# Another order of TensorE's work in a latent attention core

**Profiler page.** One profiled execution on the slowest core, in us unless ns is written; L12 is line 12 of the kernel. 1 busy time (PEld: TensorE's weight loads), 2 busy tenths in 40 slices (PEclk: granted clock), 3 DMA queues, 4 the chain that ended last, 5 costly groups with the idle time before them and its releaser, 6 DMA issues. The chain is left out here.

```text
span 5206.3 us, 69477 instructions
## 1 busy us (share of the span) xinstructions
PE 4230.2 (81%) x20468; PEld 2007.7 (39%) x20468; DVE 2901.7 (56%) x6454; ACT 2382.6 (46%) x4625; POOL 1406.0 (27%) x1234
## 2 busy tenths in 40 slices
PE   7679665675789986689599799999997978579986
PEld 5323354574432236423244333333335634312223
DVE  4458374006668841367500178787873256478876
ACT  4447241232337753246233245555551246349993
POOL 3112151221200111312000078787881212200001
PEclk9779887797879988789699899999998989679998
DMA  8555202440453426444233412121211065734321
GB/s 296 146 113 118 62 10 34 162 136 15 154 156 76 97 69 262 138 136 106 96 153 153 151 57 66 61 69 61 69 41 44 13 189 118 257 96 111 99 68 36
DMA packets 461223, 559.20 MB, mean 107 GB/s; under 512 B 80804, under 2 KB 363925, under 8 KB 448453
## 3 DMA queue, kind: packets, MB, share of 16 engines
q1 hardware_dynamic: 453440, 520.11, 33.5%
q0 software_dynamic: 6384, 32.61, 2.0%
q10 hardware_dynamic: 1068, 2.66, 0.2%
HBM read 340.80 MB, written 200.54 MB: 104 GB/s over the span
## 5 line engine op out<-in xcount | busy, mean ns | idle before, releaser
L1193 POOL TENSOR_TENSOR lc_totals<-lc_totals,lc_weights 128x1024 f32<-128x1024 f32 (+1 forms) x320 | 622.5, 1945 | 165.8 <-DVE lc_totals L1142 135.3
L1102 ACT ACTIVATE lc_weights<-ps 128x1024 f32<-128x1024 f32 x384 | 393.5, 1025 | 439.7 <-PE ps L1019 426.6
L1123 DVE TENSOR_REDUCE lc_part_max<-ps 128x2 f32<-128x1024 f32 x384 | 466.1, 1214 | 199.4 <-PE ps L999 197.8
L1019 PE MATMUL ps<-lc_q,lc_k 64*128 64x512 f32 x1536 | 395.2, 593 | 0.0
L1029 PE MATMUL ps<-lc_weights,lc_v 128*64 128x512 f32 x1536 | 371.7, 605 | 0.0
L734 DVE TENSOR_REDUCE l1x_core_part_max<-ps 128x1 f32<-128x512 f32 x512 | 316.8, 681 | 84.2 <-PE ps L558 78.2
L730 DVE CUSTOM_DVE_ANT_0 l3x_core_unused<-ps,l3x_core_mask_q 128x512 f32<-128x512 f32 x512 | 330.5, 686 | 6.9 <-DVE l3x_core_row_max L738 4.9
L693 ACT ACTIVATE l3x_core_weights<-ps 128x512 f32<-128x512 f32 x512 | 328.0, 695 | 6.6 <-PE ps L626 6.3
L189 ACT ACTIVATE proj_value<-ps 128x512 f32<-128x512 f32 (+2 forms) x352 | 180.2, 519 | 320.1 <-PE ps L159 272.6
L693 ACT ACTIVATE l1x_core_weights<-ps 128x512 f32<-128x512 f32 x512 | 266.3, 602 | 89.0 <-PE ps L626 88.8
L676 ACT ACTIVATE ps<-l3x_core_mask_k 128x512 f32<-128x512 f32 x384 | 271.0, 706 | 29.3 <-DMA l3x_core_mask_k<-in_mask_k 29.3
(11 more groups left out here) (467 smaller groups left out, 8814.7 us busy)
## 6 DMA issues: line engine op xcount, KB each, us to landing
cf_w<-in_L1f_w SPq DMA_DIRECT2D x32, 1024.0 KB, 7.2
values<-proj_value SPq DMA_DIRECT2D x112, 256.0 KB, 3.2
latent_k<-proj_value SPq DMA_DIRECT2D x96, 256.0 KB, 2.0
latent_values<-proj_value SPq DMA_DIRECT2D x96, 256.0 KB, 2.0
lc_k<-latent_k SPq DMA_DIRECT2D x32, 768.0 KB, 6.4
lc_v<-latent_values SPq DMA_DIRECT2D x32, 768.0 KB, 5.0
k_parts<-proj_parts SPq DMA_DIRECT2D x56, 384.0 KB, 2.6
q_parts<-proj_parts SPq DMA_DIRECT2D x40, 384.0 KB, 2.9
```

What stands on the lines that cost most here:

```text
L1019: mm = nc.tensor.matmul(out[j], k_tile[g % RING][strip(j), i * P:(i + 1) * P], q_tile[g % RING][strip(j), :], start=False, stop=True)
L1102: nc.scalar.activation(weights[:, i % TILES, :, :], k.ps[:, B0 + (i % 2) * HEADS:B0 + (i % 2 + 1) * HEADS, 0:nq], ACT.Exp, scale=scale).th ...
L1123: nc.vector.reduce_max(own, k.ps[:, A0:A0 + HEADS, :], AX).then_inc(a_taken, 1)
L1193: nc.gpsimd.tensor_tensor(total, total, own, ALU.add).then_inc(added_by_pool, 1)
```

**Old kernel.**

| what | value |
|---|---|
| time, median of 3 runs | 5208.15 us (5204.34 to 5211.82) |
| the profiled execution's own time | 5208.15 us |
| its span in the profile | 5206.3 us |
| PE busy in the span | 4230.2 us (81%) |
| DVE busy | 2901.7 us (56%) |
| ACT busy | 2382.6 us (46%) |
| POOL busy | 1406.0 us (27%) |
| line 1102, ACT, exponentials of the core, x384 | 393.5 us, mean 1025 ns |
| line 1123, DVE, maxima of pass A, x384 | 466.1 us, mean 1214 ns |
| line 1193, POOL, sums of weights, x320 | 622.5 us, mean 1945 ns |
| line 1019, PE, f32 scores, x1536 | 395.2 us, mean 593 ns |
| line 1029, PE, product with the values, x1536 | 371.7 us, mean 605 ns |

**Computes.**

```python
# heads, dim_head = 16, 64; scale = dim_head ** -0.5
x = layer_norm(x, ln_m_g, ln_m_b)            # 1024 context rows
lat = layer_norm(latents, ln_l_g, ln_l_b)    # 512 rows
q = lat @ Wq
kv = jnp.concatenate([x, lat], axis=1) @ Wkv
k, v = jnp.split(kv, 2, axis=-1)
q, k, v = (split_heads(q), split_heads(k), split_heads(v))
dots = jnp.einsum('bhid,bhjd->bhij', q, k) * scale
attn = jax.nn.softmax(dots, axis=-1)
out = jnp.einsum('bhij,bhjd->bhid', attn, v)
out = out.transpose(0, 2, 1, 3).reshape(b, m, heads * dim_head)
return out @ Wout
```

**Change tried.** TensorE's order within a group changes. Before, the loop takes two tiles at a time: scores, scores, pass A, then the values of the two tiles before, then pass A. After, it takes one tile at a time: scores and pass A at every tile, and after those of an even tile the values of the two tiles before. The two tiles' values thus stand between the scores of an even tile and those of the next odd tile. `AHEAD` falls from 4 to 3, in all engines: pass A runs one product less ahead, and the transpose of the maxima (`turn`) and their negation (`negate`) stand at tile 9 instead of tile 8. Number, shape and operands of the instructions stay the same.

```diff
-    NP, AHEAD = len(PAIRS), 4
+    NP, AHEAD = len(PAIRS), 3
...
             def group(b, g):
                 last, following = later(b, g, -1), later(b, g, 1)
-                for i in range(0, nkt, 2):
+                for i in range(nkt):
                     scores(b, g, i)
-                    scores(b, g, i + 1)
-                    beside_values, beside_scores = pair_at(b, g, i), pair_at(b, g, i + 1)
-                    if exists(*beside_values[:2]):
-                        pass_a(*beside_values)
+                    pair = pair_at(b, g, i)
+                    if exists(*pair[:2]):
+                        pass_a(*pair)
+                    if i == 0 and exists(*last):
+                        weigh(*last, nkt - 2)
+                        weigh(*last, nkt - 1)
+                    elif i % 2 == 0 and i:
+                        weigh(b, g, i - 2)
+                        weigh(b, g, i - 1)
+                    if i == 2 and exists(*last):
+                        spread(*last, at(b, g, 1, 1))
                     if i == nkt - AHEAD and exists(*following):
                         turn(*following)
-                    if i:
-                        weigh(b, g, i - 2)
-                        weigh(b, g, i - 1)
-                    elif exists(*last):
-                        weigh(*last, nkt - 2)
-                        weigh(*last, nkt - 1)
-                    if i == 2 and exists(*last):
-                        spread(*last, at(b, g, 1, 1))
-                    if exists(*beside_scores[:2]):
-                        pass_a(*beside_scores)
```

**Estimate beforehand.** The prediction took TensorE as the bound of the attention core. Bank waits of 3.0 us and a row wait of about 1.5 us, 4.5 us in some 30 groups, add 135 us: 5343 us, range 5285 to 5405 us.

**Outcome.** Run time went up by 1.4%.

| | before | after |
|---|---|---|
| median | 5208.93 us (4 runs) | 5283.24 us (4 runs) |
| lowest to highest | 5204.34 to 5211.82 us | 5279.83 to 5288.88 us |
| span of the profiled execution | 5206.3 us | 5283.5 us |
| ratio, 95% interval | | 1.0145 (1.0133 to 1.0157) |

What follows compares the result with a forecast made beforehand.

Steps and rivals of the forecast that it cites:

- That TensorE is the bound of this stage: In the latent attention core, some 913 us of the span, TensorE is the bound, busy 225.69 of 230 us.
- That an uneven distance on one pair of PSUM banks makes TensorE wait: Products of pass A come 3.2 and 1.3 us apart instead of about 2.3; the short distance lacks 0.5 us.
- The size of that wait: Between products of pass A: closest distance 1.8 us, and 0.6 us of wait a round with VectorE's other work.
- The term of 3.0 us for five rounds: Waits of pass A on its banks: 0.6 us for each of about 5 rounds of a group, 3.0 us.
- The wait for the row: At each group's start, the first scores wait about 1.5 us for the negated maxima, turned at tile 9.
- The sum: Both waits together: 4.5 us in each of some 30 groups, 135 us, giving 5343 us.
- the low end of its range: 5285 us: in the attention groups, only waits of 0.35 us and rows that land early.
- The way to the other side: Early release and no 0.1 us gap before values give back 19 us over 192 rounds: 5189 us; faster had chance 0.04.

**Why the prediction had the direction right and the size wrong.**

**The cause.** The kernel took 74 us more because TensorE, full before, now waits in every group (two heads of one batch, 32 in all) at two places. The larger is VectorE's reduction between two products of pass A, the bf16 products whose maxima VectorE takes, that now stand too close together: TensorE waits 0.41 us at four places of a group, and at a fifth the transpose of the maxima fills most of that time. The smaller is the row of negated maxima at the start of the next group, 0.74 us. With the reduction halved and the lead of pass A back at four products both waits are gone: the new order took 5200.3 us, and the old order, with the same halved reduction, 5193.7 us. Of the 72 us that the new order costs at that lead with whole reductions, 7 us are left. The two waits are thus shown as the cause of nearly all of the loss.

**That TensorE is the bound of this stage** held. It was busy 225.69 of 230 us before and 215.80 after, and a group grew from 28.75 to 31.22 us.

**That an uneven distance on one pair of PSUM banks makes TensorE wait** held, and is the main part. The reductions begin 0.42 us after the product and last 1.23 us. The next product follows at 1.70 us, where the order would have it at 1.29. With the new order and the old lead of four products the kernel took 5278.8 us, so this part alone makes nearly the whole loss; with the reductions halved, in the new order, a round of two tiles went back from 4.98 to 4.55 us.

**The size of that wait was the step that failed.** The prediction took 1.8 us as the closest distance between two products of pass A and then 0.6 us of wait a round, since VectorE's additions and reciprocals would push some reductions further. The release took 0.05 us instead of the 0.1 assumed, and the additions and reciprocals cost nothing, as they fell into the long distance of 3.3 us: in a group read from the trace the rounds are 4.97 to 4.99 us, whether a reciprocal stands in them or not. The term of 3.0 us for five rounds measured 5 x 0.43 = 2.15 us, and less still, since the transpose of the maxima, 0.2 us of TensorE's time before, now falls into one of these waits: 1.95 us.

**The wait for the row** was foreseen with the right mechanism, but forecast at 1.5 us, and it measured 0.74: the second term that was too large. The row landed 3.60 us after it was ready; the prediction had only an upper bound of 4.4 us, the distance to scores that were not waiting, and took "little less than that". A distance to work that was not waiting bounds a latency, and does not measure it. The row was also ready earlier, 2.34 us after the product of pass A beside tile 9 instead of 2.9, in good part because VectorE's subtraction, the last step before the transfers, took 0.28 us where it had taken 0.69. On the other side TensorE's work up to the scores lasted 5.20 us instead of 5.6: 2.34 + 3.60 - 5.20 = 0.74.

**The sum**: 1.95 + 0.74 is 2.7 us in the group read from the trace and 2.47 us in the mean of 31, against 4.5 forecast. The forecast of 5343 us stood 60 us too high and the low end of its range, 5285 us, lay 2 us above the measured 5283.24 us. That low end, with waits of 0.35 us and an early row, comes to 2.6 us in each of 30 groups, close to what happened; it was meant as the extreme, and the kernel landed on it because both terms were smaller at once. At 1.45% the loss is also under the 2% of a clear slowdown, for which the prediction gave 0.93.

**The way to the other side**, by which reductions released early and a closed gap of 0.1 us ahead of the products with the values would make the kernel faster, did not come about. The reductions held the products back, and the gap is the same in both orders (0.31 us from pass A to values against 0.21 to 0.22 us between products of one kind). It goes with the change of shape between the products. A kernel with the values of one tile behind each product of pass A, which made this change 12 times in a group instead of 6, had no bank waits and still took 5242.1 us, as going over and back costs about 0.24 us.

**What was not foreseen** is that the two parts of the change cost together little more than either alone. The shorter lead alone, in the old order, took 5278.7 us, by a wait of 1.53 us for the row and one of about 0.9 us behind a late addition on VectorE. The new order alone took 5278.8 us. Both together took 5283.2 us and not 5350. For one group the traces show where the rest went. The wait for the row takes the place of a sixth wait on the banks (0.41 us), and the transpose falls into another (0.2 us). The wait of 0.9 us does not arise. And the wait for the row is 0.74 us instead of 1.53, mostly because VectorE's subtraction took 0.28 us in the changed kernel and 0.94 us in the old order with the shorter lead. The same subtraction explains why halving the reductions in the changed kernel still left 5230.3 us: it took 0.99 us there, and the wait for the row grew to 1.07 us. In the traces the long subtractions stand beside an addition on GpSimd and the short ones in a gap between two; no run was made to test that. A third wait was hidden as well: with the reductions halved, the first values of each group wait 0.27 us in the new order for ScalarE's copy of the last sums.

**What to carry to other kernels.**

Where a product and its reader share one buffer, the order of the producer sets the distance between two products; it must hold the reader's start, its length and the release at every place, here 1.70 us, and an even spread of 2.2 to 2.4 us held it while 1.29 and 3.3 us did not, although the mean was the same. Before waits are added up, ask which of them stand on the same engine in series: here one wait took the place of another, and two changes that cost 72 us each alone cost 74 us together. A delay also moves the other engines against each other, and so changes the length of their steps, as with the subtraction of 0.28 or 0.99 us. And a change of product shape on TensorE was paid each time: values one tile at a time made a group 1.29 us longer than values in pairs.

**What the runs showed of the hardware that was not expected.**

- Going from products of 64 rows to values of 128 rows on 64 columns and back cost about 0.24 us beside the products' own time (0.09 going in, 0.15 coming out), at full clock. The Trainium skill, "TensorEngine Tiling (Array Packing)", section "Key Properties", says that a change of the tiling mode drains TensorE; the distances of 0.31 against 0.22 us and of 1.01 against 0.86 us agree with a cost of that kind, though no run here separates a drain from other causes.
- VectorE's addition of two SBUF tensors took 0.68 us at most places and up to 2.8 us at others, with GpSimd busy beside it on its own additions, and its small subtraction of two SBUF tensors 0.28 us in a gap of GpSimd and 0.99 us beside it, while the reductions from PSUM stayed at 1.16 to 1.23 us. The Trainium skill, "SBUF — State Buffer", section "Who interferes with whom", says that a VectorE instruction with two SBUF inputs contends with a GpSimd instruction that reads SBUF, and a reduction does not; the rows agree, but none of the runs took GpSimd's work away to test it.
